# Attention plus experts: the rows of x and ctx normalised once and turned over by block transposes and DRAM, in place of TensorE transposes

**Trace summary.** The page is one execution under the profiler, slowest core; times in us unless marked ns, Lnnn a source line. Parts: engine busy times, 40 slices in busy tenths (PEclk is TensorE's granted clock), DMA queues, the critical chain, the costliest instruction groups (busy, mean ns, idle before and its releaser), DMA issues. The chain is left out here.

```text
span 705.8 us, 18044 instructions
## 1 busy us (share of the span) xinstructions
PE 688.9 (98%) x6037; PEld 638.4 (90%) x6038; DVE 474.6 (67%) x993; ACT 440.0 (62%) x1208; POOL 256.8 (36%) x406
## 2 busy tenths in 40 slices
PE   7899999999999999999999999999999999999997
PEld 7789999899899998998989978888779999999997
DVE  5878888887877878888888675364635675333343
ACT  4797887878878878788787875341334554223232
POOL 4924223332332321422546541057040453423333
PEclk9999999999999999999999999999999999999999
DMA  8344444444454444444445433003566996767660
GB/s 297 93 119 107 121 109 115 122 105 113 111 126 111 97 130 110 108 121 104 119 121 134 116 79 127 1 0 114 152 199 223 334 337 237 271 233 275 224 256 12
DMA packets 54473, 103.80 MB, mean 147 GB/s; under 512 B 12700, under 2 KB 32926, under 8 KB 51744
## 3 DMA queue, kind: packets, MB, share of 16 engines
q1 hardware_dynamic: 44336, 85.80, 39.7%
q0 software_dynamic: 7072, 14.71, 7.4%
q10 hardware_dynamic: 3024, 2.76, 1.3%
HBM read 59.81 MB, written 12.74 MB: 103 GB/s over the span
## 5 line engine op out<-in xcount | busy, mean ns | idle before, releaser
L915 PE MATMUL PS<-BIG 128*128 128x256 f32 (+1 forms) x1164 | 196.0, 322 | 0.6 <-issue 0.5
L915 PEld LDWEIGHTS PS<-BIG 128*128 128x128 f32 x1164 | 166.1, 189 | 14.8 <-issue 1.0
L582 ACT ACTIVATE PR<-PS,NMX 128x256 f32<-128x256 f32 x256 | 118.1, 476 | 3.3 <-DVE NMX L740 3.3
L1908 PE MATMUL PS<-XST,W 128*128 128x128 f32 x1012 | 116.9, 275 | 0.3 <-issue 0.3
L1908 PEld LDWEIGHTS PS<-XST,W 128*128 128x128 f32 x1012 | 114.9, 192 | 0.7 <-issue 0.7
L591 ACT ACTIVATE PR<-PR,RINV 128x256 f32<-128x256 f32 x256 | 106.1, 516 | 0.3 <-DVE RINV L747 0.3
L752 DVE STREAM_TRANSPOSE PR<-PR 128x512 f32<-128x512 f32 x124 | 80.7, 690 | 2.5 <-ACT PR L591 2.0
L437 POOL DMA_DIRECT2D PT<-PR x128 | 64.8, 511 | 43.9 <-DVE PR L752 37.2
L740 DVE TENSOR_REDUCE NMX<-PS 128x4 f32<-128x1024 f32 x64 | 75.7, 1204 | 1.8 <-PE PS L973 1.8
L935 PE MATMUL PS<-KVF,WQ 128*128 128x128 f32 x512 | 65.6, 281 | 1.6 <-DVE BIG L728 1.1
L935 PEld LDWEIGHTS PS<-KVF,WQ 128*128 128x128 f32 x512 | 59.6, 191 | 7.1 <-issue 5.0
(11 more groups left out here) (190 smaller groups left out, 1193.5 us busy)
## 6 DMA issues: line engine op xcount, KB each, us to landing
W<-in_w SPq DMA_DIRECT2D x21, 1408.0 KB
PT<-PR SPq DMA_DIRECT2D x368, 64.0 KB, 2.0
PT<-PR POOLq DMA_DIRECT2D x128, 64.0 KB, 2.4
W<-in_w SPq DMA_DIRECT2D x8, 640.0 KB
xs_sorted<-ZERO SPq DMA_DIRECT2D x26, 128.5 KB, 3.2
W<-in_w SPq DMA_DIRECT2D x8, 352.0 KB
XS<-xs_sorted ACTq DMA_DIRECT2D x21, 128.5 KB
RC<-in_ctx SPq DMA_DIRECT2D x16, 128.0 KB, 2.7
```

The lines of the kernel that those rows point to most:

```text
L582: last = act.activation(probs, logits, ACT.Exp, bias=NMX[:, g, own, p % 2:p % 2 + 1], accum_out=SUM[:, p, own:own + 1])
L915: last = pe.matmul(dst, stat(s, k), mov(m, k), start=n == 0, stop=n == len(todo) - 1)
L1908: last = pe.matmul(h[:, P * c:P * (c + 1)], lhs13(W13[par], k, c), XST[par][:, k, :], start=k == 0, stop=k == KD - 1)
```

**Timings so far.**

| | before |
|---|---|
| time, median of three (lowest to highest) | 704.41 us (704.39 to 704.54) |
| the profiled execution: its time, and its span | 707.51 us, 705.8 us |
| PE busy over the span | 688.9 us (98%) |
| DVE, ACT, POOL busy | 474.6 (67%), 440.0 (62%), 256.8 us (36%) |
| PE busy in 0 to 10, 10 to 20, 20 to 45 us | 6.89, 8.80, 22.65 us |
| PE busy in 80 to 500 us; DVE, ACT in the same | 416.37 of 420 us; 318.71, 305.04 us |
| busy in 240 to 266 us, one batch of the loop | PE 26.00, DVE 21.24, ACT 21.31, POOL 7.68 us |
| granted clock of TensorE | 1.00 in every stretch |
| the 60 transposes of CN and XN in the loop (L907) | 272 ns each, from 24.5 to 378.2 us |

**Task.**

```python
def _layernorm(x, axis=-1, eps=1e-05):
    m = jnp.mean(x, axis=axis, keepdims=True)
    v = jnp.var(x, axis=axis, keepdims=True)
    return (x - m) / jnp.sqrt(v + eps)

def cross(x, latents, shift, scale, ln1_w, ln1_b, ln2_w, ln2_b, Wq, Wkv, Wo):   # _L0_xcond_ref
    x = layer_norm(x, ln1_w, ln1_b)              # here x is ctx_1024: (16, 128, 256)
    lat = layer_norm(latents, ln2_w, ln2_b)      # latents is _layernorm(x): x is normalised twice
    lat = lat * (1.0 + scale[:, None, :]) + shift[:, None, :]
    q = jnp.einsum('bld,ed->ble', lat, Wq)       # 16 heads of 64
    kv = jnp.einsum('bld,ed->ble', jnp.concatenate((x, lat), axis=-2), Wkv)     # 256 keys
    ...                                          # softmax over the keys, times v, heads joined
    return jnp.einsum('ble,de->bld', out, Wo)

x = x + cross(ctx_1024, _layernorm(x), cond_1024, cond_1024, ...)
x = x + experts(_layernorm(x), ...)              # a shared expert and the best of 8 for each token
```

**Change tried.** The rows of batch 0 are still turned over by TensorE. For every later batch CN and XN lie side by side in one tile (CXN), VectorE transposes its 32x32 blocks in one instruction, SP stores the tile to DRAM (`turned`) and reads it back in four loads with the blocks put on their partitions (INT), and VectorE applies scale and shift from there. The loads are issued in the middle of the copies of the probabilities of a batch's second half. The second normalisation of x is left to a factor: its mean is zero, and its variance is v/(v + eps), so that both together are the factor TWICE * (v + EPS_TWICE) ** -0.5: the power is done once, and TWICE is folded into the scale of the condition. At the start the queries' low part, ScalarE's rounding of the value weights and the transposes of the first rows change places. The features of the attention's inputs are permuted on the host to fit the block order (the hunk on `kernel` is left out, like those on names and tile sizes alone).

```diff
@@ -34,6 +34,10 @@
 HP = NP // 2
 LOOPS = (NB - 4) // 2
 EPS = 1e-5
+
+
+EPS_TWICE = EPS * EPS / (1.0 + EPS)
+TWICE = (1.0 + EPS) ** -0.5
 QSCALE = 1.0 / DH ** 0.5
 
 NE = 8
...
@@ -157,8 +162,15 @@
         LATC = sb("LATC", [128, KD, NB])
         AFF = sb("AFF", [128, 2, KD])
 
-        CN = sb("CN", [128, D])
-        XN = sb("XN", [128, D])
+
+
+
+        CXN = sb("CXN", [128, 4, 2, 64])
+        CN, XN = CXN[:, :, 0, :], CXN[:, :, 1, :]
+        CXN_ALL = CXN[:, :, :, :].rearrange("p j t f -> p (j t f)")
+        CN_FIRST, XN_FIRST = CXN_ALL[:, 0:D], CXN_ALL[:, D:2 * D]
+        INT = sb("INT", [128, 4, 2 * 64])
+        turned = mem["turned"]
         ST = sb("ST", [128, 4, 6])
         MV = sb("MV", [128, 4, 2])
         VE = sb("VE", [128, 4])
...
@@ -321,7 +337,21 @@
                 dst = base[P * n:P * (n + 1), :] if isinstance(n, int) else base[bass.ds(n * P, P), :]
                 sp.dma_start(dst, X2[:, :]).then_inc(d_x1, 16)
 
-            def move_probs(b, H):
+            def store_inputs(n):
+                sp.wait_ge(v_cxn, n)
+                if not isinstance(n, int) or n > 1:
+                    sp.wait_ge(d_int, 16 * 4 * (n - 1))
+                sp.dma_start(turned, CXN_ALL).then_inc(d_turned, 16)
+
+            def load_inputs(n):
+                sp.wait_ge(d_turned, 16 * n)
+                if not isinstance(n, int) or n > 1:
+                    sp.wait_ge(v_kvf, n)
+                for j in range(4):
+                    sp.dma_start(INT[QUADS[j], :, :],
+                                 turned[:, 128 * j:128 * (j + 1)].rearrange("(i a) f -> a i f", i=4)).then_inc(d_int, 16)
+
+            def move_probs(b, H, inputs=None):
                 h = 2 * b + H
 
                 sp.wait_ge(v_tr, HP * (h + 1))
@@ -331,16 +361,24 @@
                     for j in range(4):
                         if j not in kept(b, H, i):
                             sp.dma_start(PT[H][QUADS[j], i, :, :, :], PR[H][QUADS[i], j, :, :, :]).then_inc(d_pt[H], 16)
+                    if i == 1 and inputs is not None:
+                        load_inputs(inputs)
 
             def batch(n, rows=True, first=False, last=False):
+                if first:
+                    store_inputs(1)
                 if rows:
                     load_rows(n + 2)
+                if first:
+                    load_inputs(1)
                 move_probs(n, 0)
                 load_residual(n)
                 if not first:
                     store_sum(n - 1)
+                if rows:
+                    store_inputs(n + 2)
                 if not last:
-                    move_probs(n, 1)
+                    move_probs(n, 1, inputs=n + 2 if rows else None)
 
             load_rows(0)
             sp.dma_start(LNP[:, :, :], a["ln"]).then_inc(d_small, 16)
...
@@ -399,9 +437,10 @@
         @block.gpsimd
         def _(pool):
             pool.memset(MHALF[:, :], -0.5).then_inc(p_const, 1)
-            pool.memset(ZERO[:, 0:D], 0.0).then_inc(p_const, 1)
-            pool.memset(ZERO[:, D:DI], NOBODY).then_inc(p_const, 1)
-            pool.memset(EPST[:, :], EPS).then_inc(p_const, 1)
+            pool.memset(C[:, NB - 1, 0:D], 0.0).then_inc(p_const, 1)
+            pool.memset(C[:, NB - 1, D:DI], NOBODY).then_inc(p_const, 1)
+            pool.memset(EPST[:, 0:1], EPS)
+            pool.memset(EPST[:, 1:2], EPS_TWICE).then_inc(p_const, 1)
             pool.memset(IDENT[:, :], 0.0).then_inc(p_ident, 1)
             pool.wait_ge(p_ident, 1)
             pool.affine_select(out=IDENT[:, :], in_=IDENT[:, :], compare_op=ALU.not_equal, fill=1.0,
@@ -423,7 +462,6 @@
 
             def norms(n):
                 rstd(0, 2, v_mv, p_ve, p_rs, n + 1)
-                rstd(2, 1, v_mv2, p_ve2, p_rs2, n + 1)
 
             def keep_probs(b, H):
 
@@ -484,7 +522,7 @@
                 return part
 
             norms(0)
-            pool.wait_ge(v_xn, 1)
+            pool.wait_ge(v_xn1, 1)
             keys_lo(pool, 0, 1, p_wk_lo)
             pool.wait_ge(a_ctx0, 1)
             pool.tensor_tensor(KVL[0][:, :, 0:P], KVF[0][:, :, 0:P], KVH[0][:, :, 0:P].bitcast(FP32),
@@ -651,10 +689,10 @@
             act.activation(KVH[0][:, :, P:KEYS], KVF[0][:, :, P:KEYS], ACT.Copy).then_inc(a_kvh, 1)
             keys_hi(1)
             q_hi(0, 0)
-            values_hi(1)
             for i in range(2):
                 k_hi(0, 0, i)
-            values_hi(0)
+            for k in (1, 0):
+                values_hi(k)
 
             batch(0, 0, first=True)
             with act.Fori(0, LOOPS) as i:
@@ -683,44 +721,45 @@
                 dve.bn_aggr(MV[:, 0, :], ST[:, 0, :])
                 dve.bn_aggr(MV[:, 1, :], ST[:, 1, :]).then_inc(v_mv, 1)
 
-            def norm_rows(n, guard=True):
+            def norm_rows(n):
                 dve.wait_ge(p_rs, n + 1)
-                if guard:
-                    dve.wait_ge(t_in, n)
-                dve.tensor_scalar(CN[:, :], RC[:, :], MV[:, 0, 0:1], RS[:, 0:1], ALU.subtract, ALU.mult)
-                dve.tensor_scalar(XN[:, :], RX[:, :], MV[:, 1, 0:1], RS[:, 1:2], ALU.subtract, ALU.mult)\
-                   .then_inc(v_xn1, 1)
+                if isinstance(n, int) and n == 0:
+                    cn, xn, rc, rx = CN_FIRST, XN_FIRST, RC[:, :], RX[:, :]
+                else:
+                    cn, xn, rc, rx = CN, XN, *(t[:, :].rearrange("p (j f) -> p j f", j=4) for t in (RC, RX))
+                dve.tensor_scalar(cn, rc, MV[:, 0, 0:1], RS[:, 0:1], ALU.subtract, ALU.mult)
+                dve.tensor_scalar(xn, rx, MV[:, 1, 0:1], RS[:, 1:2], ALU.subtract, ALU.mult).then_inc(v_xn1, 1)
+
+            def transpose_inputs(n):
                 dve.wait_ge(v_xn1, n + 1)
-                dve.bn_stats(ST[:, 2, :], XN[:, :]).then_inc(v_st2, 1)
-                dve.wait_ge(v_st2, n + 1)
-                dve.nop(nofuse=True)
-                dve.bn_aggr(MV[:, 2, :], ST[:, 2, :]).then_inc(v_mv2, 1)
-
-            def norm_again(n):
+                dve.transpose(CXN_ALL, CXN_ALL).then_inc(v_cxn, 1)
+
+            def conditions(n):
 
                 dve.tensor_copy(AFF[:, 0, :], col(LATA, n))
                 dve.tensor_copy(AFF[:, 1, :], col(LATC, n)).then_inc(v_aff, 1)
-                dve.wait_ge(p_rs2, n + 1)
-                dve.tensor_scalar(XN[:, :], XN[:, :], MV[:, 2, 0:1], RS[:, 2:3], ALU.subtract, ALU.mult)\
-                   .then_inc(v_xn, 1)
 
             def modulate(n, par):
 
-                dve.wait_ge(t_in, n + 1)
                 dve.wait_ge(v_aff, n + 1)
+                dve.wait_ge(d_int, 16 * 4 * n)
                 if not isinstance(n, int) or n > 1:
                     dve.wait_ge(p_kvl, n - 1)
+                keys = KVF[par][:, :, :].rearrange("p k (t i q) -> p k t i q", t=2, i=4)
                 for k in range(KD):
-                    src = PS[:, OB, KEYS * k:KEYS * (k + 1)]
-                    if not (isinstance(n, int) and n == 0):
-                        modulate_ctx(k, par)
-                    last = dve.tensor_scalar(KVF[par][:, k, P:KEYS], src[:, P:KEYS], AFF[:, 0, k:k + 1],
-                                             AFF[:, 1, k:k + 1], ALU.mult, ALU.add)
+                    dve.tensor_scalar(keys[:, k, 0, :, :], INT[:, :, 32 * k:32 * (k + 1)], LNP[:, 0, k:k + 1],
+                                      LNP[:, 1, k:k + 1], ALU.mult, ALU.add)
+                    last = dve.tensor_scalar(keys[:, k, 1, :, :], INT[:, :, 64 + 32 * k:64 + 32 * (k + 1)],
+                                             AFF[:, 0, k:k + 1], AFF[:, 1, k:k + 1], ALU.mult, ALU.add)
                 last.then_inc(v_kvf, 1)
 
-            def modulate_ctx(k, par):
-                return dve.tensor_scalar(KVF[par][:, k, 0:P], PS[:, OB, KEYS * k:KEYS * k + P], LNP[:, 0, k:k + 1],
-                                         LNP[:, 1, k:k + 1], ALU.mult, ALU.add)
+            def modulate_first(bank, i, scale, shift):
+
+                for k in range(KD):
+                    at = KEYS * k + P * i
+                    last = dve.tensor_scalar(KVF[0][:, k, P * i:P * (i + 1)], PS[:, bank, at:at + P], scale[:, k:k + 1],
+                                             shift[:, k:k + 1], ALU.mult, ALU.add)
+                return last
 
             def q_lo(h, H):
                 dve.wait_ge(a_q, h + 1)
@@ -811,7 +850,7 @@
                         expert_input(b - 2)
                     row_max(h, 1)
                     if first:
-                        norm_again(1)
+                        conditions(1)
                 elif norm:
                     norm_stats(b + 2)
                 if not final:
@@ -837,7 +876,8 @@
                         modulate(b + 1, 1 - par)
                     transpose_blocks(h, H, 1)
                 if H == 1 and norm:
-                    norm_again(b + 2)
+                    conditions(b + 2)
+                    transpose_inputs(b + 2)
                 if not final:
                     for p in (2, 3):
                         transpose_blocks(h, H, p)
@@ -854,22 +894,23 @@
```

(71 more changed lines are left out.)

**Effect.** Change in run time: -0.38%.

The changed kernel takes 701.75 us, the median of six runs (700.68 to 702.54), against 704.40 us for the kernel before, also six runs (703.88 to 705.76). The ratio is 0.9962, with a 95% interval of 0.9952 to 0.9971: 2.65 us or 0.4% faster. 698.0 us was predicted, and a range of 694.5 to 703.0 us holds the time, but the forecast gain of 6.4 us is more than twice the measured one.

A forecast was written before the change was run, and what follows sets the result against it. The prediction took TensorE to set the attention's pace, busy for 416.37 of 420 us. It summed 704.4 - 6.6 (transposes) - 2.2 (start) + 2.4 (copies' stalls) = 698.0 us, with a range of 694.5 to 703.0 us.

The forecast's parts named there:

- The transposes' worth: TensorE's stream in the attention: four transposes fewer in each of 15 batches, 60 at 0.11 us apart, 6.6 us off.
- The copies: Values product of each second half: four loads among SP's twelve copies bring stalls of 0.17 us in 14 batches, 2.4 us.
- The start: Two TensorE waits go, 1.12 us before the second query products and 1.54 us before the first transposes; 2.2 of 2.66 gained.
- the 6.6 us: Forecast gain on TensorE from 60 transposes taken out, four for each of 15 batches, at 0.11 us each.
- one landing time of 2 us for everything: In the copies of each second half: data lands 2.0 us after the last issue, between 254.1 and 254.7 us.
- the side: Whole kernel: chance 0.87 for faster by over 0.2%, 0.05 for within 0.2%, 0.08 for slower.

**Why the prediction was wrong.**

**The main cause of the outcome.** TensorE sets the pace (in the kernel before it was busy for 416.37 of the 420 us from 80 to 500 us), and it no longer turns the inputs of any batch but the first: of the 60 transposes taken out of it, 56 stood where nothing took their place, four in each of 14 batches. Laid side by side at the logits of the 32 halves (two to a batch, counted from 0), the traces show a gain of 0.42 us a batch, 14 times 0.42 or 5.9 us. Of that 2.1 us goes in the profiled execution to four waits ahead of the product of probabilities and values (0.31, 0.31, 0.84 and 0.68 us more than before; the first of them for the values, the others for copied probabilities). And 0.5 us was lost at the start, where 2.2 us had been forecast as a gain. 3.18 us is left at the last logits, and the medians of the whole, 704.40 and 701.75 us, differ by 2.65 us.

**The transposes' worth: right.** The forecast took them at their distance of 0.11 us, not at their duration of 0.27 us, and so at 0.44 us a batch; the traces show 0.42 us. At 0.27 us each it would have been 16 us.

**The copies: near in size by luck, wrong in place.** It was forecast that the four loads of turned rows, put between the twelve copies of probabilities that SP issues in the second half of a batch, would use up a slack of 2.2 to 2.8 us and cost 2.4 us in all, 0.17 us in each of 14 batches. In the profiled execution they cost nothing in eleven batches, and 1.8 us in three places: half 3, and halves 25 and 27, about where TensorE, ScalarE and POOL leave their loops. With the loads left out of all batches but one, these three waits of TensorE went, one at half 0 grew by 0.2 us, the last logits started 1.54 us sooner, and the kernel took 698.99 us. The three waits differ from trace to trace: 1.0 to 2.7 us together in the six kernels that have the loads. Four loads took SP 1.9 us, within the 1.6 to 2.5 us that the forecast had. What it left out is that such a slack is not spent evenly: at halves 25 and 27 a few copies land up to 3.1 us after their issue, instead of 2.0 us. In the kernel before the slack had covered that, and hand-overs of 8.60 instead of 7.52 us, without any wait of TensorE. Most of the slow hand-overs stand beside a 16 KB packet of an instruction queue (47 of 56 that took over 0.9 us, in eight traces), and one runs over the last copy of half 25; that the packets are the cause is not shown.

**The start: the step that failed.** The forecast said that two waits of TensorE vanish, 1.12 and 1.54 us, and took 2.2 us of the 2.66 as gained. Both did vanish, and at the second group of logits (half 1) the kernel was 1.56 us ahead. One half later it was 0.5 us behind. So this term was off by 2.7 us, of 3.75 us by which the whole was missed; the first batch's four transposes, counted in the 6.6 us though they stood inside one of the two waits, and 0.5 us between the last logits and the medians of the whole are most of the rest.

What sets the third group of logits is the moment at which VectorE has modulated the second batch's rows, that is, applied scale and shift to them. The traces of all eight kernels give the same distance:

| | modulation ends | third logits | distance |
|---|---|---|---|
| before | 28.65 | 38.42 | 9.77 |
| changed kernel | 29.15 | 38.92 | 9.77 |
| POOL waits for the normalised rows | 29.47 | 39.26 | 9.79 |
| block transpose behind the keys' low parts | 29.37 | 39.13 | 9.76 |
| loads of turned rows issued only for the second batch | 29.18 | 38.97 | 9.79 |
| both (POOL waits, block transpose later) | 29.57 | 39.35 | 9.78 |
| both, and the weights of the shared expert behind the turned rows | 27.63 | 37.44 | 9.81 |
| four of POOL's eight splits of output weights put off until the modulation is done | 28.46 | 38.24 | 9.78 |

The first logits vary from 16.41 to 18.71 us over these kernels and alone don't decide the third: with the first at 16.41 us the third came at 39.35 us, the latest of all. VectorE does this modulation in a fixed place of its order, ahead of three block transposes and the maxima, so that all that follows moves with it. Three things decide when it ends. In the changed kernel itself the last two did: its modulation began at 27.36 us, against 27.33 us before, although the rows had landed at 26.6 us, and took 1.79 instead of 1.32 us, which is the 0.5 us lost. The first takes over as soon as the others are mended, and so keeps the 2.2 us from being won:

- The rows come through DRAM, and the way there leads behind the weights. The store was issued at 17.99 us and its data was there for loading at 22.85 us; between 10 and 23 us the queues moved 345 GB/s. Issued sooner, it only waited longer: in the kernel with both start edits (POOL waits for the normalised rows, the block transpose stands behind the keys' low parts) it was issued at 16.70 us, took 7.4 us to landing, and VectorE idled for 2.39 us. With 1.4 MB of weights behind it instead of ahead of it, in that same kernel, the landing took 3.7 us, and the third logits started 1.91 us sooner; the kernel took 699.48 instead of 701.14 us. The Trainium skill, page "DMA: Bandwidth & Descriptors", section "Queues, rings and completion order", on HWDGE ordering, has it that on each DMA engine the descriptors of a ring are consumed in ring order. This case's traces agree, by these 7.4 and 3.7 us, but a mere sharing of the bandwidth would fit them too. The forecast counted one landing time of 2 us for everything.
- VectorE's passes from SBUF to SBUF are held up by POOL. The two normalising passes took 1.36 and 1.37 us with POOL's two subtractions of 1.28 us beside them and 0.41 us each once POOL waited. The modulating passes took 1.79 us together at the start (up to 2.17 us in the other kernels with POOL beside them) and 1.08 us once POOL stood still; that kernel as a whole took 703.0 us, since the work put off then held up POOL's next normalisation, so the slowing is shown, and a cheap way round it is not. Those of the kernel before, which read PSUM, ran at 0.37 to 0.41 us each beside the same work of POOL. By the Trainium skill, page "SBUF — State Buffer", section "Who interferes with whom", VectorE in a two-port mode and GpSimd take one pair of ports in turn, each for a whole instruction. The traces agree: a pass begun beside a subtraction lasts about as long as the subtraction. The change moved VectorE's reads from PSUM to SBUF, and moved POOL's subtractions forward on top of VectorE's passes, and the forecast weighed neither. The kernel before's start already showed it: two copies of 128 x 2 elements took 0.66 and 1.31 us beside POOL's work, and 0.13 and 0.16 us in the loop.
- ScalarE's first normalisation, ahead of the block transpose that stands before the modulation, began at 25.75 us before and 25.77 us after. The first logits were 0.49 us late, from the two slow normalising passes, and that cancelled what was won between them and this point. Where the first logits came 1.9 to 2.3 us sooner, it began at 23.49 to 23.91 us.

**The range.** 701.75 us lies inside 694.5 to 703.0 us, and the side was right. The likeliest time was not: the start's term was the only one with no wait put against it. The unevenness of the copies' waits is in no term either, and that its sum came near the forecast is luck.

**What to carry to other kernels.**

When a wait disappears, look for who is released by it, and what they then run beside. A round trip through DRAM costs its place in the queue, not the median landing time: where the program's big loads were in flight the store took 4.8 us here, and 2.0 us elsewhere. A slack of 2 us on a path that repeats is an insurance for the few passes in which copies land late; spend it, and the waits come in those passes alone. When a step is repaired and the time doesn't move, look at what has become the last to arrive: here it was first VectorE's slow passes, then the store behind the weights.

**What the runs showed of the hardware.**

- A normalising pass of VectorE over 128 x 256 numbers from SBUF to SBUF took 0.41 us alone and 1.36 us beside POOL's subtraction; a block transpose of 128 x 512 numbers took 0.69 to 0.71 us in either case, and a subtraction that reads PSUM 0.65 to 0.69 us.
- An SP hand-over of a 64 KB copy between two SBUF tiles took 0.63 us, and one of a 64 KB load of 512-byte rows from DRAM 0.47 us (1.90 us for four).
- Of 56 hand-overs of SP that took over 0.9 us, in eight traces from 30 to 420 us, 47 overlap a 16 KB packet of an instruction queue. Two stores of 128.5 KB took SP 1.99 us beside such a packet, and 0.97 us in the same batch where the copies ahead of them were done sooner. The cause is not isolated.
- A store of 256 KB to DRAM landed 2.0 us after its issue in the middle of the attention, and 4.2 to 7.4 us after it with weight loads ahead of it, while the queues moved 342 to 347 GB/s.
